# A decoder layer on one core: the attention's opening step moved into the first stage's tail, and its key and value projections in split form

## The edit

The attention's weights, the projections of batches 0 and 1 (keys) and 0 to 3 (queries), batch 0's values, the bf16 parts, and batch 0's stack are done at the ends of the first stage's steps 14, 15 and 16, in buffers laid over those of the first stage that are no longer used. The attention then starts at batch -2 in place of -4. Everywhere in the attention, key and value projections take the context and the weights split in high and low float32r, with three products; VectorE splits the context once for each batch (two more instructions), and one load of the context serves both. Keys go from slots 0 and 2 to 8 and 10, values from 6, 8 and 10 (two batches ahead) to 2, 4 and 6 (three ahead), and the order of the DMA queue and of GpSimd's work changes with them. Forty filler instructions ahead of TensorE's first projection (LEAD) go.

```diff
+def early_sync(sp, g, m, io, gla):
+    if g == 14:
+        sp.wait_ge(gla["hats_done"], GROUPS)
+        for dst, src in ((wk), (wv), (wq), (vmask), (bk), (bq)):
...
+        sp.dma_start(t["ctxr"][:, 0:SC], io["ctxT"][:, 0:SC]).then_inc(s["ctx_in"], 16)
+    if g == 15:
+        sp.wait_ge(s["ctx_low"], 1)
...
+        sp.wait_ge(s["k3"], KE)
+        sp.dma_start(m.kscr[0:1]..., t["kp"]...).then_inc(s["kscr_in"], 16)
...
+        sp.wait_ge(s["q3"], 1)
+        sp.dma_start(m.qscr[0:2]..., t["qp"]...).then_inc(s["qscr_in"], 16)
+        sp.wait_ge(s["cleared"], 1)
...
+def early_tensor(pe, g, m):
+    if g == 15:
+        pe.wait_ge(s["w_low"], 2)
+        pe.wait_ge(s["ctx_low"], 1)
+        keys(0, 0, a)
+        keys(0, 1, b)
...
+        queries(0, 0, a)
...
+        queries(0, 1, b)
+    if g == 16:
...
+        keys(1, 0, a)
+        keys(1, 1, b)
+        queries(1, 0, a)
+        values(0, b)
+        values(1, a)
+        values(2, b)
...
+def early_vector(dve, g, m):
+    if g == 14:
+        dve.wait_ge(s["w_here"], 6 * 16)
...
+        split_context(0)
+    if g == 15:
+        split_context(1)
...
+def early_pool(pool, g, m, gla):
+    if g == 14:
+        pool.wait_ge(gla["v_ps"], GROUPS)
+        pool.memset(t["QS00"][:, :, :], 0.0)
+        pool.memset(t["KS00"][:, :, :], 0.0).then_inc(s["cleared"], 1)
+    if g == 15:
+        keys(0)
...
+    if g == 16:
+        keys(1)
@@ attention_phase @@
-        todo = {0: ("k", b + 4, 0), 2: ("k", b + 4, 1), 4: ("q", p + 2 + j, 1 - j), 6: ("v", b + 2, 0), 8: ("v", b + 2, 1), 10: ("v", b + 2, 2)}
+        todo = {8: ("k", b + 4, 0), 10: ("k", b + 4, 1), 5: ("q", p + 2 + j, 1 - j), 2: ("v", b + 3, 0), 4: ("v", b + 3, 1), 6: ("v", b + 3, 2)}
...
-                    pe.matmul(pj[:, 0:SC], wk[:, i * 128:(i + 1) * 128], ctxK[:, :], start=True, stop=True).then_inc(s["k_ps"], 1)
+                    product(pe, pj[:, 0:SCE], [w[:, i * 128:(i + 1) * 128] for w in wkp], [c[:, :] for c in ctxp[jq]], True, True).then_inc(s["k_ps"], 1)
...
-                    pe.matmul(pj[:, 0:E], ctxV[:, CHUNK[i]:CHUNK[i] + 128], wv[:, :], start=True, stop=True).then_inc(s["v_ps"], 1)
+                    product(pe, pj[:, 0:E], [c[:, CHUNK[i]:CHUNK[i] + 128] for c in ctxp[jq]], [w[:, :] for w in wvp], True, True).then_inc(s["v_ps"], 1)
...
-            steps(pe, -2, 2, N - 4, N + 1, step)
+            steps(pe, -1, 2, N - 4, N + 1, step)
...
+                        if slot == 1 and there(b + 4, B):
+                            dve.wait_ge(s["ctx_in"], (b + 5) * 16)
...
+                            high(dve, ctxp[j][0][:, :], ctxr[:, :]).then_inc(s["ctx_high"], 1)
+                        if slot == 4 and there(b + 4, B):
...
+                            dve.tensor_tensor(ctxp[j][1][:, :], ctxr[:, :], ctxp[j][0][:, :], ALU.subtract).then_inc(s["ctx_low"], 1)
...
-            for j in range(2):
-                dve.memset(QS[0][j][:, :, :], 0.0)
-                ms = dve.memset(KS[0][j][:, :, :], 0.0)
+            dve.memset(QS[0][1][:, :, :], 0.0)
+            dve.memset(KS[0][1][:, :, :], 0.0).then_inc(s["ones_done"], 1)
```

More of the change, by code:

```diff
@@ L141, in reached, with shared_tiles, overlaid, tiles @@
     return a if n == 1 else bass.AP(tensor=a.tensor, offset=a.offset, ap=[list(a.ap[0]), list(a.ap[1]), [stride, n], list(a.ap[2])])
+def shared_tiles(nc, m, ctx):
+    def overlaid(first, second):
+        def tiles(stack, todo):
+            return {n: stack.enter_context(nc.sbuf_tensor(n, shape, dt)) for n, shape, dt in todo}
+        def size(todo):
+            return sum(-(-int(np.prod(shape[1:])) * (2 if dt == BF16 else 4) // 32) * 32 for _, shape, dt in todo)
+        with ExitStack() as early:
+            a = tiles(early, first)
+        b = tiles(ctx, second)
+        if size(first) > size(second):
+            tiles(ctx, [("rest_of_" + first[0][0], [128, (size(first) - size(second)) // 4], F32)])
+        return a, b
+    W = SEG * S
+    g1, a1 = overlaid(
+        [("pre", [128, 2, W], F32), ("ex", [128, 2, W], F32), ("sg", [128, 2, W], F32), ("kk", [128, SEG, S], F32), ("qq0", [128, SEG, S], F32),
+         ("qq1", [128, SEG, S], F32), ("cum", [128, SEG, S], F32), ("dist", [128, LEVELS, SEG, S], F32), ("dec", [128, LEVELS + 1, SEG, S], F32)],
+        [("wk", [C, E], F32), ("wv", [C, E], F32), ("wq", [128, KE, E], F32), ("vmask", [128, CHUNKS], F32), ("bk", [128, KE], F32), ("bq", [128, KE], F32),
+         ("bqs", [128, KE], F32), ("wkp0", [C, E], F32R), ("wkp1", [C, E], F32R), ("wvp0", [C, E], F32R), ("wvp1", [C, E], F32R), ("ctxr", [C, SCE], F32),
+         ("ctxp00", [C, SCE], F32R), ("ctxp01", [C, SCE], F32R), ("ctxp10", [C, SCE], F32R), ("ctxp11", [C, SCE], F32R),
+         ("kf", [128, KE, SC], F32), ("kr", [128, KE, SC], F32), ("kp", [128, 3, KE, SC], BF16),
+         ("qf", [128, 2, KE, S], F32), ("qr", [128, 2, KE, S], F32), ("qp", [128, 2, 3, KE, S], BF16)])
+    g2, a2 = overlaid(
+        [("w_inp0", [128, KE, 3 * E], F32R), ("w_inp1", [128, KE, 3 * E], F32R), ("xT0", [128, KE, GT], F32), ("xT1", [128, KE, GT], F32)]
+        + [(f"xp{k}{i}", [128, KE, GT], F32R) for k in range(2) for i in range(2)],
+        [("KS00", [SHIFT_ROW + 1, NH, SC], BF16), ("QS00", [SHIFT_ROW + 1, NH, S], BF16), ("V0", [128, 2, CHUNKS, NH, VW], F32)])
+    m.gla = {**g1, **g2}
+    m.att = {**a1, **a2}
+    names = ("w_here ready cleared ones_done ones_in w_high w_low ctx_clear ctx_in ctx_high ctx_low k_ps q_ps v_ps k_sb q_sb v_sb k1 k_rest k2 k3 q1 q_rest q2 q3 "
+             "kscr_in qscr_in").split()
+    m.att_sem = {n: ctx.enter_context(nc.semaphore("a_" + n)) for n in names}
+    m.stack_in = [ctx.enter_context(nc.semaphore(f"a_stack_in{j}")) for j in range(2)]
+    m.kscr = nc.dram_tensor("k_parts", (B, 3, KE, 128, SC), BF16, kind="Internal").ap()
+    m.qscr = nc.dram_tensor("q_parts", (B, 3, KE, 128, S), BF16, kind="Internal").ap()
@@ new lines, in rows @@
+def rows(scr, b, part, n, onward):
+    a = scr[bass.ds(b, 1)].rearrange("a c t (d h) n -> (a c t d) (h n)", h=NH)[part * DK:(part + 1) * DK, :]
+    return bass.AP(tensor=a.tensor, offset=a.offset, ap=[list(a.ap[0]), [a.ap[0][0] * DK if onward else 0, n], list(a.ap[1])])
+def early_sync(sp, g, m, io, gla):
+    s, t = m.att_sem, m.att
+    if g == 14:
+        sp.wait_ge(gla["hats_done"], GROUPS)
+        for dst, src in ((t["wk"][:, :], io["Wk"]), (t["wv"][:, :], io["Wv"]), (t["wq"][:, :, :], io["Wq"].rearrange("(k p) n -> p k n", p=128)),
+                         (t["vmask"][:, :], io["c_vmask"]), (t["bk"][:, :], io["bk"]), (t["bq"][:, :], io["bq"])):
+            sp.dma_start(dst, src).then_inc(s["w_here"], 16)
+        sp.dma_start(t["ctxr"][:, 0:SC], io["ctxT"][:, 0:SC]).then_inc(s["ctx_in"], 16)
+    if g == 15:
+        sp.wait_ge(s["ctx_low"], 1)
+        sp.dma_start(t["ctxr"][:, 0:SC], io["ctxT"][:, SC:2 * SC]).then_inc(s["ctx_in"], 16)
+        sp.wait_ge(s["k3"], KE)
+        sp.dma_start(m.kscr[0:1].rearrange("a c t p n -> p (a c t) n"), t["kp"][:, :, :, :].rearrange("p c t n -> p (c t) n")).then_inc(s["kscr_in"], 16)
+        sp.wait_ge(s["ctx_low"], 2)
+        sp.dma_start(t["ctxr"][:, 0:SC], io["ctxT"][:, 2 * SC:3 * SC]).then_inc(s["ctx_in"], 16)
+        sp.wait_ge(s["q3"], 1)
+        sp.dma_start(m.qscr[0:2].rearrange("b c t p n -> p (b c t) n"), t["qp"][:, :, :, :, :].rearrange("p b c t n -> p (b c t) n")).then_inc(s["qscr_in"], 16)
+        sp.wait_ge(s["cleared"], 1)
+        sp.wait_ge(s["kscr_in"], 16)
+        for first, n, _ in RUNS:
+            sp.dma_start(t["KS00"][first:first + 2 * n * DK:2, :, :], rows(m.kscr, 0, 0, n, True)).then_inc(m.stack_in[0], 16)
+        sp.wait_ge(s["qscr_in"], 16)
+        for first, n, part in RUNS:
+            sp.dma_start(t["QS00"][first:first + 2 * n * DK:2, :, :], rows(m.qscr, 0, part, n, False)).then_inc(m.stack_in[0], 16)
@@ new lines, in early_tensor, with keys, queries, values @@
+def early_tensor(pe, g, m):
+    s, t, a, b = m.att_sem, m.att, m.bank[0], m.bank[1]
+    def keys(q, i, out):
+        product(pe, out[:, 0:SCE], [t[f"wkp{x}"][:, i * 128:(i + 1) * 128] for x in range(2)], [t[f"ctxp{q}{x}"][:, :] for x in range(2)], True, True).then_inc(s["k_ps"], 1)
+    def queries(q, i, out):
+        for e in range(KE):
+            mm = pe.matmul(out[:, 0:GT], t["wq"][:, e, i * 128:(i + 1) * 128], m.x1T[:, e, q * GT:(q + 1) * GT], start=(e == 0), stop=(e == KE - 1))
+        mm.then_inc(s["q_ps"], 1)
+    def values(i, out):
+        product(pe, out[:, 0:E], [t[f"ctxp0{x}"][:, CHUNK[i]:CHUNK[i] + 128] for x in range(2)], [t[f"wvp{x}"][:, :] for x in range(2)], True, True).then_inc(s["v_ps"], 1)
+    if g == 15:
[3 more added lines that the diff above has]
+        keys(0, 1, b)
+        pe.wait_ge(s["k_sb"], 1)
+        queries(0, 0, a)
+        pe.wait_ge(s["k_sb"], 2)
+        queries(0, 1, b)
+    if g == 16:
+        pe.wait_ge(s["ctx_low"], 2)
+        pe.wait_ge(s["q_sb"], 1)
+        keys(1, 0, a)
+        pe.wait_ge(s["q_sb"], 2)
+        keys(1, 1, b)
```

(142 more changed lines are left out.)

103 lines of the change are left out of this document (43 added, 60 removed).

## The program it belongs to

```python
def reference(x, ctx, ...):
    x = _layernorm(x + gated_linear_attention(x, W_in, W_out, W_g1, W_g2, ln_w))
    # cross attention, 16 heads of 16:
    qh = (x @ Wq + bq).reshape(B, LQ, 16, 16).transpose(0, 2, 1, 3)
    kh = (ctx @ Wk + bk).reshape(B, LKV, 16, 16).transpose(0, 2, 1, 3)
    vh = (ctx @ Wv + bv).reshape(B, LKV, 16, 16).transpose(0, 2, 1, 3)
    attn = softmax(einsum('bhqd,bhkd->bhqk', qh, kh) / 4)
    out = einsum('bhqk,bhkd->bhqd', attn, vh)
    x = _layernorm(x + concat(out) @ Wo + bo)
    return _layernorm(x + ffn(x, W1, b1, W2, b2, scale))
```

## Baseline

| what | us |
|---|---|
| median of 3 runs (lowest to highest) | 1150.78 (1146.21 to 1151.26) |
| profiled execution | 1150.95 |
| its span | 1148.8 |
| TensorE busy over the span | 957.7 (83%) |
| VectorE busy | 779.1 (68%) |
| ScalarE busy | 583.8 (51%) |
| GpSimd busy | 584.2 (51%) |

### Profiler output for the unedited kernel

One profiled execution on the slowest core, in us unless ns is written; L12 is line 12 of the kernel. 1 busy time (PEld: TensorE's weight loads), 2 busy tenths in 40 slices (PEclk: granted clock), 3 DMA queues, 4 the chain that ended last, 5 costly groups with the idle time before them and its releaser, 6 DMA issues. The chain is left out here.

```text
span 1148.8 us, 27757 instructions
## 1 busy us (share of the span) xinstructions
PE 957.7 (83%) x9176; PEld 761.1 (66%) x9176; DVE 779.1 (68%) x1459; ACT 583.8 (51%) x1188; POOL 584.2 (51%) x663
## 2 busy tenths in 40 slices
PE   3588878887734799999999999999984799999996
PEld 2577868877612466666666666666662678788776
DVE  3589888888551466666666666666743877777775
ACT  1566566566211367766667767767762222332222
POOL 4667786775365455555555555555101543333333
PEclk9799999999856899999999999999995799999999
DMA  4100110000016877776676676667501100000001
GB/s 124 33 25 18 32 32 23 25 24 16 9 44 172 198 186 177 179 175 170 165 181 176 168 184 177 169 178 176 121 3 55 41 5 21 21 20 19 18 19 33
DMA packets 88739, 103.68 MB, mean 90 GB/s; under 512 B 33586, under 2 KB 81780, under 8 KB 85492
## 3 DMA queue, kind: packets, MB, share of 16 engines
q1 hardware_dynamic: 88676, 102.87, 34.7%
HBM read 74.81 MB, written 27.87 MB: 89 GB/s over the span
## 5 line engine op out<-in xcount | busy, mean ns | idle before, releaser
L902 DVE TENSOR_REDUCE nm<-bank 112x1 bf16<-112x375 f32 (+1 forms) x352 | 243.3, 723 | 113.3 <-PE bank L811 113.3
L938 ACT ACTIVATE PT<-bank 128x448 f32<-128x448 f32 x384 | 205.3, 545 | 146.7 <-PE bank L824 144.2
L811 PE MATMUL bank<-KS,QS 126*112 126x375 bf16 x512 | 140.0, 334 | 11.5 <-ACT mT L963 5.4
L1320 POOL TENSOR_TENSOR hT<-h,hT 128x448 fp32r<-128x448 f32 x64 | 82.0, 1314 | 131.1 <-DVE hT L123 131.1
L824 PEld LDWEIGHTS bank<-QS,KS 127*128 127x128 bf16 x1536 | 109.5, 98 | 58.4 <-ACT PT L938 10.2
L824 PE MATMUL bank<-QS,KS 127*128 127x112 bf16 x1536 | 139.1, 213 | 8.2 <-DMA QS<-mT 5.6
L1285 ACT ACTIVATE h<-bank,b 128x448 f32<-128x448 f32 x64 | 40.7, 636 | 126.1 <-PE bank L1160 122.0
L130 PEld LDWEIGHTS bank<-w,hT 128*112 128x112 f32 x768 | 96.8, 182 | 8.8 <-issue 6.0
L130 PE MATMUL bank<-w,hT 128*112 128x256 f32 x768 | 101.3, 289 | 1.5 <-POOL hT L1320 1.5
L1026 POOL TENSOR_TENSOR xres<-x,b_rows 112x256 f32 (+1 forms) x32 | 23.2, 726 | 148.8 <-DVE x L919 148.8
L789 PE MATMUL bank<-PT,V 128*17 128x112 f32 x3072 | 98.5, 261 | 0.2 <-ACT aT L943 0.2
(11 more groups left out here) (161 smaller groups left out, 2044.1 us busy)
## 6 DMA issues: line engine op xcount, KB each, us to landing
k_parts<-kp SPq DMA_DIRECT2D x32, 562.5 KB, 4.5
KS<-k_parts SPq DMA_DIRECT2D x32, 562.5 KB, 5.1
KS<-k_parts SPq DMA_DIRECT2D x32, 375.0 KB, 5.9
ctxK<-in_ctxT SPq DMA_DIRECT2D x32, 187.5 KB, 2.7
KS<-k_parts SPq DMA_DIRECT2D x32, 187.5 KB, 6.0
ctxV<-in_ctxT SPq DMA_DIRECT2D x32, 187.5 KB, 3.4
q_parts<-qp SPq DMA_DIRECT2D x16, 336.0 KB, 3.9
QS<-q_parts SPq DMA_DIRECT2D x32, 168.0 KB, 5.6
```

Of the source, the lines that this page charges most:

```text
L811: mm = pe.matmul(mx_bank[bank_of(g, h - first)][0:S, 0:SC], QS[kk][jj][0:SHIFT_ROW, h, :], KS[kk][jj][0:SHIFT_ROW, h, :], start=True, stop ...
L902: dve.tensor_reduce(nm[:, first:first + n], src, AX.X, ALU.max, negate=True).then_inc(s["max_done"], 1)
L938: act.activation(PT[(j * SLOTS + slot) % RING][:, :], st_bank[slot % 2][:, 0:W], ACT.Exp).then_inc(s["pt_done"], 1)
L1320: pool.tensor_tensor(hT[1][:, t, :], h[:, t, :], hT[0][:, t, :], ALU.subtract).then_inc(s["h_low"], 1)
```

## On the chip

Run time went down by 2.6%.

The kernel with the change took 1119.05 us as the median of 4 runs (1116.71 to 1123.9), the kernel before 1151.02 us beside it (1146.21 to 1153.93). The ratio is 0.9742, 95% interval 0.9701 to 0.9784: about 32 us less.

What follows compares the result with a forecast made beforehand. The prediction took TensorE, busy 97%, to pace the steady batches, and the opening to hold 68 us with little running. 1150.8 less 23 (opening) less 24 (split products) gave about 1104 us, 1082 to 1124 in 8 of 10 cases.

Steps and rivals of the forecast that it cites:

- The opening's terms: From the first stage's end to batch 0's second pass: 68 us less 35 less 10, a gain of 23 us.
- 35 us that stay: Attention's opening: VectorE's clearing, copies and first reductions, then the maxima's way to the stack, still delay batch 0 35 us.
- 10 us by which the first stage's tail grows: First stage's end: VectorE's weight and context splits and GpSimd's chain of parts add an estimated 10 us before engines meet.
- 18 us of clearing and copies: Attention's opening, VectorE: some 18 us of clearing and copies stay ahead of the way from first row maximum to batch 0.
- 18 us from the first row maximum to batch 0: Attention's opening: the last part, from 372 to 390 us in the old profile, was taken to stay at 18 us.
- the split products as the steady gain: Steady batches, TensorE: split key and value products save 1.4 us a batch, counted as 0.85 for overlap; 24 us over 28 batches.
- The 0.13 us a matmul: First stage's split matmuls, 1.55 us for 12 at 256 columns, used to price value products at 0.39 us, keys at 0.57.
- The reading behind it: Steady batches: TensorE, busy 97% against VectorE 65%, ScalarE 69% and DMA 69%, sets the pace.
- The way to slower that was named: In-order queues hold the first stage's last steps 40 us; single context buffer delays VectorE's maxima: about 1165 us; slower, chance 0.04.

## Review

### Why the prediction was right in its direction and 15 us too low

**The main cause of the 32 us is the opening.** Batch 0's second pass started at 372.05 us in place of 390.11, 18 us earlier (368 to 372 us in four more kernels with the same early work). With that work issued after the first stage's last step, batch 0 started at 382.52 and the kernel took 1131.67 us against 1119.05. So 10.5 us of the 18 went with the overlap. At most 4.0 of them are an accident of that variant, in which a VectorE cast of 7.92 us held up the first keys and GpSimd stood 3.95 us for them; 6.5 us at least are overlap. The other 7.6 us remain when nothing overlaps. They are a difference: which part of the shorter way to batch 0 gives them, no run shows.

**The opening's terms.** The forecast was 68 us less 35 us that stay less 10 us by which the first stage's tail grows: 23 us. Measured: 68.5, 35.8 and 14.7, so 18.1. The 35 us came out right by some luck: 18 us of clearing and copies were 20.9, and 18 us from the first row maximum to batch 0 were 14.9. The tail was under-sized by 4.7 us (1.4 to 4.7 over the five kernels): VectorE, which takes its instructions in order, stood 4.29 us for the early weights at the end of step 14 and only then split them, partly held by GpSimd's clearing. It took up the first stage's next work 8.0 us after the piece ahead of it, where it had been 0.6 us.

**The step that failed: the split products as the steady gain.** The forecast counted 0.85 us a batch, 24 us in all, since a split product was to cost 0.39 us (values) and 0.57 us (keys) in place of 0.64 and 0.90. It cost 0.62 and 0.79 us, which is 0.27 us a batch of TensorE's busy time where the rows of the forecast gave 1.4. The 0.13 us a matmul came from a run of twelve in the first stage. In the attention a product stands alone, and with a single matmul in it a value product is still busy for 0.41 us and a key product for 0.44; only the two matmuls added to it come at 0.11 and 0.17 us each. With float32 products put back and TensorE's loop at its old place, the kernel took 1117.99 us against 1119.05, and its batches 476.4 us against 474.3: the split gave 2 us and not 24.

**The reading behind it failed too.** TensorE was busy for 97% of a batch, and I took it for the one that sets the pace. With two of the three matmuls of each key and value product left out, 1.27 us of columns less a batch, a usual batch took 14.6 us in place of 14.83: the time turned into waits for the row maxima (14.0 us in 300, from 5.3) and for their transposed copy mT (9.3 us, from none). That kernel had four stalls besides, and its batches are read between them. So the busy time has slack in it. That the chain from scores to maxima, mT and exponentials is about as long as TensorE's list is what these waits suggest; it isn't shown.

**What the batches did gain, 10 us, came mostly with the order of the pieces,** which the forecast left out. The pace went from 15.21 to 14.83 us, and with float32 products in the new order it was 14.89, so all but 0.06 us came without the split. Before, TensorE waited 5.1 us in 300 for the eviction of mT, behind a value product at slot 8. A key product stands there now, and that wait is gone, though waits of 5.3 us for the row maxima and of 3.1 us for nothing that the profile shows stand in its place. Swapping only these two pieces back brought a wait of 6.1 us for mT and a pace of 15.00 us, so this one placement makes 0.17 of the 0.38 us. A second load of the context left the pace at 14.84 us, so the load that fell away isn't the cause. The remaining 0.15 us or so are put down to the rest of the new order (keys late, values early, and the queues behind them) by exclusion alone; it wasn't tested piece by piece, and the cause stays open.

**The way to slower that was named** has a grain of truth: in-order queues did hold the first stage, by 14.7 us and not 40. One that wasn't named was nearer. The same early opening with float32 products, its loop 29 instructions earlier in TensorE's program than in the kernel before, took 1161.33 us, slower than the kernel before, from four stalls of about 10 us.

The sum: 18 + 10 us, with 2.5 us of feed-forward that vary from run to run, against 23 + 24. Two errors partly met: a gain that came to 2 us in place of 24, and one of about 8 us that wasn't foreseen. That the time lies inside the range of 1082 to 1124 us is owed to the second: without it the kernel would have taken about 1127 us (an estimate).

### What to carry to other kernels

A stage's dead time at its end is worth filling, but whatever waits there stands in front of the old stage's last work on its engine: put a wait for a load at the latest point of an in-order queue that still serves it (advice from the 4.29 us above; no run here moved the wait). A busy share near 100% doesn't prove that an engine sets the pace; look for where it waits when its work shrinks, and price a short product from short products, not from a long run of matmuls. When a variant of a looped kernel differs by tens of microseconds that no instruction explains, compare the packets of the instruction queues before believing either theory: some fillers ahead of the loop (29 here) can undo it.

### What the runs showed of the hardware

**The place of a loop in TensorE's program can cost 40 us.** With the same instructions in the loop, 29 fillers ahead of it took the kernel from 1161.33 to 1117.99 us, the instruction queue from 71 to 35 packets, and four stalls of about 10 us to none. One of them began where the stack loads filled the DMA engines (share 0.94 and 1.01 in the two stretches of 2.5 us around its start). The Trainium skill, in Runtime: NRT & Kernel Launch, section Instruction fetch mechanics, says that code comes in blocks of 16 KiB by the sequencer's own DMA queue, and that a taken branch to a block outside the current window waits for a fetch. The traces agree on the block: 0.59 MB in 36 packets and 1.16 MB in 71 are 16.4 and 16.3 KB each. The page takes that window for two blocks; here the traces differ, and the measurement decides. In the kernel before, TensorE did 1836 matmuls and as many weight loads in 150 us, which is about 1490 in a pass of four batches, more than five of the page's blocks of 256 instructions, and yet it moved 35 packets fewer than the kernel that stalled. Which places of the loop are bad, beyond those tried, no run shows, nor whether the forty fillers of the kernel before were there for this reason.

**VectorE can be held by GpSimd for the whole of an instruction.** A cast of 8 columns took 0.89 us beside a GpSimd subtraction of 0.90 us, and a cast of wv 7.92 us beside the clearing of QS and KS on GpSimd, against 0.27 us without it. In the changed kernel the same happened twice: the split of wk took 1.90 us in the first stage's hold, and in the attention's opening a cast of 128 columns took 4.67 us (346.51 to 351.18) beside a clearing of KS on GpSimd (346.01, 5.10 us). What the second costs the kernel wasn't tested. The Trainium skill, in SBUF — State Buffer, section SBUF: two separate sides, calls the port pair that the two engines share "an exclusive lock, not a bandwidth split"; the trace agrees with its ends: 516.59 + 0.89 and 516.54 + 0.90 us, or 319.60 + 7.92 and 322.28 + 5.09.
